# A convolution kernel with expert feed-forward: the coefficient stage rebuilt, four head batches in place of three, and splits moved between engines

## The diff under test

The batches become 0 to 3, 4 to 11, 12 to 19 and 20 to 31. Part of the coefficient arithmetic moves to GpSimd (`gain`), the two amplitude tables are doubled together, and D is added when K leaves PSUM instead of by extra matmuls. TensorE does the first batch's K before it picks the experts' rows, then six instead of nine matmuls of `WARM_UP`. Head 0's window is loaded in two pieces. `w_lo` is formed on VectorE in four pieces instead of on GpSimd in one. The angles and sines of the batches after the second, which all stood before step 0, now stand behind steps 2 and 5. The loop begins at step 10 instead of 6.

```diff
-BATCHES = ((0, 8), (8, 24), (24, H))
+BATCHES = ((0, 4), (4, 12), (12, 20), (20, H))
...
-WARM_UP = 9
+WARM_UP = 6
...
+            def store_k(n):
+                first, last = BATCHES[n]
...
+            row = kpad[0:1, :]
+            store_k(0)
             sp.wait_ge(zeros_stored, 16)
-            for p in range(2):
-                sp.wait_ge(first_k_stored[p], 16)
-                load_t(p, p)
-            store_k(0, (2, 3))
+            sp.wait_ge(k_stored[0], 16 * GH)
+            sp.dma_start(t_raw[:, 0, 0:P], bass.AP(row.tensor, row.offset + 1, [[1, P], [1, P]])).then_inc(
+                first_block_loaded, 16)
+            sp.dma_start(t_raw[:, 0, P:], bass.AP(row.tensor, row.offset + 1 + P, [[1, P], [1, L - P]])).then_inc(
+                t_loaded[0], 16)
+            load_t(1, 1)
             for p in range(2):
...
+                if not inner and s in (2, 5, 8):
+                    store_k((s + 1) // 3)
                 if here(s + 2, inner):
                     sp.wait_ge(u_lo_ready, s + 1)
                     load_u(s + 2, p)
                     sp.wait_ge(t_lo_ready, s + 1)
-                    if not inner and s in (0, 1):
-                        sp.wait_ge(first_k_stored[s + 2], 16)
...
+                    elif s + 2 in (4, 12):
+                        sp.wait_ge(k_stored[(s + 2) // 4 // 2 + 1], 16 * GH)
                     load_t(s + 2, p)
...
+            P_.tensor_tensor(imag2, imag, imag, ALU.mult).then_inc(pool_step, 1)
+            P_.tensor_scalar(two_c[:, 0], modes[:, 3], 2.0, None, ALU.mult).then_inc(pool_step, 1)
             pool.wait_ge(const_in_s, 16)
+            P_.tensor_scalar(two_c[:, 1], modes[:, 4], const[:, C_SIGN2:C_SIGN2 + 1], None, ALU.mult).then_inc(pool_step, 1)
+            done += 3
             pool.wait_ge(act_loaded, 16)
             P_.tensor_copy(act_f[:, :], act_i[:, :]).then_inc(pool_step, 1)
+            pool.wait_ge(pool_step, done)
+            P_.tensor_tensor(c_imag[:, :, :], two_c[:, :, :], wide_imag, ALU.mult).then_inc(pool_step, 1)
             pool.wait_ge(pool_step, done + 1)
+            P_.tensor_scalar(pick_e[:, :], act_f[0:ET, :], const[0:ET, C_PART:C_PART + 1], None,
+                             ALU.is_equal).then_inc(pick_ready, 1)
+            pool.wait_ge(rb_loaded, 16)
+            P_.tensor_copy(rb_wide[:, :, :], rb[:, :].rearrange("p (a o) -> p a o", o=1).broadcast_to([ET, 2, P])).then_inc(pick_ready, 1)
+            done += 2
+            pool.wait_ge(real_ready, 1)
+            P_.tensor_tensor(real2, re_, re_, ALU.mult).then_inc(pool_step, 1)
+            P_.tensor_tensor(c_real[:, :, :], two_c[:, :, :], wide_real, ALU.mult).then_inc(pool_step, 1)
+            pool.wait_ge(pool_step, done + 1)
+            P_.tensor_tensor(real2, real2, imag2, ALU.add).then_inc(square_ready, 1)
+            pool.wait_ge(pool_step, done + 2)
+            P_.tensor_tensor(gain[:, 2], c_real[:, 0], c_imag[:, 1], ALU.add).then_inc(pool_step, 1)
+            P_.tensor_tensor(gain[:, 1], c_imag[:, 0], c_real[:, 1], ALU.subtract).then_inc(pool_step, 1)
+            pool.wait_ge(pool_step, done + 3)
+            P_.tensor_scalar(gain[:, 0], gain[:, 2], -1.0, None, ALU.mult).then_inc(pool_step, 1)
+            done += 5
+            pool.wait_ge(pool_step, done)
+            pool.wait_ge(inv_a2_ready, 1)
+            P_.tensor_tensor(gain[:, :, :], gain[:, :, :],
+                             inv_a2[:, :].rearrange("p (a h) -> p a h", a=1).broadcast_to([P, 3, H]),
+                             ALU.mult).then_inc(gain_ready, 1)
...
+            def decays(first, last, done):
+                hs = slice(first, last)
+                for n in range(5):
+                    w = 1 << n
+                    sides = slice(0, 2) if n < 4 else slice(1, 2)
+                    count = sides.stop - sides.start
+                    base = decay[:, sides, hs] if n == 0 else pw[:, sides, n, hs]
+                    pool.wait_ge(pool_step, done)
+                    if n < 4 and first == 0:
+                        whole = decay[:, :, :] if n == 0 else pw[:, :, n]
+                        P_.tensor_tensor(pw[:, :, n + 1], whole, whole, ALU.mult).then_inc(pool_step, 1)
+                        done += 1
+                    P_.tensor_tensor(
+                        amp[:, sides, hs, w:2 * w], amp[:, sides, hs, 0:w],
+                        base.rearrange("p a (h o) -> p a h o", o=1).broadcast_to([P, count, last - first, w]),
+                        ALU.mult).then_inc(amp_c_ready if n == 4 else pool_step, 1)
...
+            done = decays(*BATCHES[0], done)
+            hs = slice(*BATCHES[0])
+            pool.wait_ge(sin_ready, 2)
+            pool.wait_ge(amp_c_ready, 1)
+            P_.tensor_tensor(amp_c[:, hs], amp_c[:, hs], sin_c[:, hs], ALU.mult).then_inc(table_ready, 1)
...
-            P_.tensor_tensor(w_lo[:, :, 0:L], w_raw[:, :, :], w_hi[:, :, 0:L].bitcast(f32), ALU.subtract).then_inc(w_ready, 1)
-            decays(*BATCHES[1])
+            done = decays(*BATCHES[1], done)
             pool.wait_ge(t_lo_ready, 1)
             split_t(1, 1)
-            decays(*BATCHES[2])
             def split(h, p, inner):
                 split_u(h, p)
                 split_t(h, p)
-            steps(pool, split, 2, H)
+            split(2, 0, False)
+            done = decays(*BATCHES[2], done)
+            split(3, 1, False)
+            split(4, 0, False)
+            done = decays(*BATCHES[3], done)
+            steps(pool, split, 5, H)
...
             sines(0)
+            for p in range(2):
+                split_u(p, p, 16)
+            act.wait_ge(w_loaded, 16)
+            for j in range(J):
+                A.activation(w_hi[:, j, 0:L], w_raw[:, j], ACT.Copy).then_inc(w_hi_ready, 1)
             act.wait_ge(picked, 2)
             A.activation(lora_b[0:3 * E * R, :], pick_ps[0:3 * E * R, :], ACT.Copy, scale=SCALING).then_inc(lora_b_hi, 1)
+            act.wait_ge(first_block_loaded, 16)
+            A.activation(t_hi[:, 0, 0:P], t_raw[:, 0, 0:P], ACT.Copy).then_inc(first_block_hi, 1)
+            act.wait_ge(t_loaded[0], 16)
+            A.activation(t_hi[:, 0, P:], t_raw[:, 0, P:], ACT.Copy).then_inc(t_hi_ready, 1)
+            split_t(1, 1, 16)
             A.activation(lora_b[LORA_K - 2:LORA_K, :], b_raw[LORA_K - 2:LORA_K, :], ACT.Copy).then_inc(lora_b_hi, 1)
             act.wait_ge(picked, 3)
             A.activation(w_hi[:, :, L:], pick_a_ps, ACT.Copy).then_inc(w_hi_ready, 1)
-            act.wait_ge(w_loaded, 16)
-            A.activation(w_hi[:, :, 0:L], w_raw[:, :, :], ACT.Copy).then_inc(w_hi_ready, 1)
-            k_out(0, (2, 3))
-            for p in range(2):
-                split_t(p, p, 16)
             sines(1)
-            sines(2)
...
-                if not inner and s in (2, 4):
-                    k_out(s // 2, (2, 3))
+                if not inner and s in (2, 5):
+                    sines((s + 4) // 3)
...
+            t_e = did(V.tensor_tensor(em1[:, :], ex_q[:, 0], ex_2k[:, 0], ALU.mult))
+            dve.wait_ge(square_ready, 1)
+            V.reciprocal(inv_a2[:, :], tmp[1][:, :]).then_inc(inv_a2_ready, 1)
             dve.wait_ge(decay_ready, 1)
...
+            t_n = did(V.tensor_tensor(cos_less_one, decay[:, 0], cos1[:, :], ALU.mult))
+            t_i = did(V.tensor_tensor(tmp[5][:, :], decay[:, 0], half[:, 1], ALU.mult))
             after(t_e)
             t_e = did(V.scalar_tensor_tensor(em1[:, :], ex_2k[:, 0], -1.0, em1[:, :], ALU.add, ALU.add))
-            after(t_f)
-            t_f = did(fine_whole(hs))
+            dve.wait_ge(gain_ready, 1)
+            after(t_i)
+            t_p = did(V.tensor_tensor(prod[:, 1], gain[:, 1:3], pair(tmp[5]), ALU.mult))
             after(t_e)
...
+            t_n = did(V.tensor_tensor(tmp[6][:, :], cos_less_one, em1[:, :], ALU.add))
+            after(t_n)
+            t_n = did(V.tensor_tensor(prod[:, 0], gain[:, 0:2], pair(tmp[6]), ALU.mult))
+            after(t_n)
+            t_p = did(V.tensor_tensor(coef[:, :, :], prod[:, 0], prod[:, 1], ALU.add))
...
             def sides(n):
                 hs = slice(*BATCHES[n])
                 c = coef[:, :, hs].rearrange("p a (h o) -> p a h o", o=1).broadcast_to([P, 2, hs.stop - hs.start, FINE])
-                if n:
-                    dve.wait_ge(sin_ready, 2 * n + 1)
-                    dve.wait_ge(amp_c_ready, n + 1)
-                    V.tensor_tensor(amp_c[:, hs], amp_c[:, hs], sin_c[:, hs], ALU.mult).then_inc(table_ready, 1)
-                dve.wait_ge(sin_ready, 2 * n + 2)
-                dve.wait_ge(amp_f_ready, n + 1)
+                dve.wait_ge(sin_ready, 2 * n + 1)
                 after(t_p)
                 link(V.tensor_tensor(sin_f[:, :, hs], sin_f[:, :, hs], c, ALU.mult))
                 link(V.tensor_tensor(sin_f[:, 0, hs], sin_f[:, 0, hs], sin_f[:, 1, hs], ALU.add))
+                dve.wait_ge(amp_c_ready, n + 1)
```

(184 more changed lines are left out.)

249 lines of the change are left out of this document (74 added, 175 removed).

## The program it belongs to

```python
mask = (jnp.arange(Lq) < length[:, None]).astype(u.dtype)
u_m = u * mask[:, None, :]
dt = jnp.exp(log_dt)
A = -jnp.exp(log_A_real) + 1j * A_imag
dtA = A * dt[:, None]
P = dtA[:, :, None] * jnp.arange(length, dtype=jnp.float32)
Cs = Cc * (jnp.exp(dtA) - 1.0) / A
K = 2.0 * jnp.einsum('hn,hnl->hl', Cs, jnp.exp(P)).real
y = causal_convolution(u_m, K)        # by rfft and irfft of length 2 * Lq
y = (y + u_m * D[:, None]) * mask[:, None, :]

# feed-forward with 4 active experts of rank 8, on the last axis of y (512)
base = jnp.einsum('bth,oh->bto', y, W_base) + b_base
z = jnp.einsum('bth,erh->bter', y, lora_A[active])
contribs = jnp.einsum('bter,eor->bteo', z, lora_B[active]) * SCALING
logits = jnp.einsum('bth,eh->bte', y, router_W)[..., active] + router_b[active]
alpha = jax.nn.softmax(jnp.log(domain_prior[active] + EPS) + logits, axis=-1)
out = x + base + jnp.einsum('bteo,bte->bto', contribs, alpha)
```

## Baseline

| | |
|---|---|
| Time, median of 3 runs | 214.87 us (214.1 to 215.21) |
| Span of the profiled execution | 211.8 us, 4437 instructions |
| Busy: PE, PEld | 191.8 us (91%), 180.6 us (85%) |
| Busy: DVE, ACT, POOL | 130.7 us (62%), 98.8 us (47%), 105.0 us (50%) |
| Chain that ended last | PE 77%, DVE 17%, issue 1%, ACT 1%, DMA 1% |

### Profiler output for the unedited kernel

One profiled execution on the slowest core, in us unless ns is written; L12 is line 12 of the kernel. 1 busy time (PEld: TensorE's weight loads), 2 busy tenths in 40 slices (PEclk: granted clock), 3 DMA queues, 4 the chain that ended last, 5 costly groups with the idle time before them and its releaser, 6 DMA issues.

```text
span 211.8 us, 4437 instructions
## 1 busy us (share of the span) xinstructions
PE 191.8 (91%) x1303; PEld 180.6 (85%) x1303; DVE 130.7 (62%) x363; ACT 98.8 (47%) x278; POOL 105.0 (50%) x118
## 2 busy tenths in 40 slices
PE   0688709979999999999999999999999999999992
PEld 0465609979999999999999999999999999999991
DVE  4999996866465555546556655556555555555653
ACT  2552233544454555555555555555555555555331
POOL 3789958804444444444444444444444444544000
PEclk9999955999999999999999999999999999999999
DMA  3900804306737565565565565565666665566332
GB/s 99 336 34 10 239 4 149 102 0 199 197 111 243 164 212 183 196 206 185 202 194 197 203 197 194 193 199 199 200 192 195 193 204 196 194 198 211 99 110 99
DMA packets 20788, 35.67 MB, mean 168 GB/s; under 512 B 3574, under 2 KB 3990, under 8 KB 20652
## 3 DMA queue, kind: packets, MB, share of 16 engines
q1 hardware_dynamic: 20780, 35.58, 52.6%
HBM read 27.10 MB, written 8.47 MB: 168 GB/s over the span
## 4 chain that ended last, share of the span: by engine, by line
PE 77%; DVE 17%; issue 1%; ACT 1%; DMA 1%; DVEq 0%
PE ffn_ps L841 44%; PE conv_ps L827 26%; PE ffn_ps L856 4%; DVE ang_c L581 3%; PE zt_ps L851 2%; DVE sin_f L670 1%; DVE amp_f L672 1%; DVE amp_c L666 1%; DMA modes<-modes_in 1%; DVE o_sb L729 1%; DVE ang_c L584 1%; DVE ang_f L602 1%; DVE c L758 1%; DVE ang_c L590 1%; ACT c_hi L472 1%
## 5 line engine op out<-in xcount | busy, mean ns | idle before, releaser
L331 POOL TENSOR_TENSOR u_lo<-u_raw,u_hi 128x512 fp32r<-128x512 f32 x32 | 41.4, 1295 | 80.2 <-ACT u_hi L398 80.2
L841 PE MATMUL ffn_ps<-w_hi,c_hi 128*128 128x292 f32 (+1 forms) x256 | 78.7, 307 | 0.2 <-DVE o_sb L729 0.2
L841 PE MATMUL ffn_ps<-w_hi,c_lo 128*128 128x292 f32 (+1 forms) x256 | 74.2, 290 | 0.0
L841 PE MATMUL ffn_ps<-w_lo,c_hi 128*128 128x292 f32 (+1 forms) x256 | 73.9, 289 | 0.0
L841 PEld LDWEIGHTS ffn_ps<-w_hi,c_hi 128*128 128x128 f32 x256 | 48.6, 190 | 0.5 <-issue 0.3
L841 PEld LDWEIGHTS ffn_ps<-w_lo,c_hi 128*128 128x128 f32 x256 | 48.7, 190 | 0.0
L841 PEld LDWEIGHTS ffn_ps<-w_hi,c_lo 128*128 128x128 f32 x256 | 48.5, 189 | 0.0
L335 POOL TENSOR_TENSOR t_lo<-t_raw,t_hi 128x512 fp32r<-128x512 f32 x31 | 40.4, 1303 | 4.2 <-DVE t_lo L717 2.0
L760 DVE TENSOR_TENSOR c_lo<-c,c_hi 128x512 fp32r<-128x512 f32 x32 | 22.2, 692 | 27.6 <-ACT c_hi L472 27.6
L827 PE MATMUL conv_ps<-u_hi,t_lo 128*128 128x512 f32 (+3 forms) x128 | 27.1, 335 | 5.9 <-DVE t_lo L717 5.9
L402 ACT ACTIVATE t_hi<-t_raw 128x512 fp32r<-128x512 f32 x32 | 20.2, 630 | 19.5 <-DMA t_raw<-kpad 19.5
(11 more groups left out here) (144 smaller groups left out, 205.7 us busy)
## 6 DMA issues: line engine op xcount, KB each, us to landing
u_raw<-u_in SPq DMA_DIRECT2D x32, 256.0 KB, 3.1
t_raw<-kpad SPq DMA_DIRECT2D x32, 256.0 KB, 3.7
x_sb<-x_in SPq DMA_DIRECT2D x32, 256.0 KB, 3.1
out<-o_sb SPq DMA_DIRECT2D x32, 256.0 KB, 2.0
w_raw<-wt_in SPq DMA_DIRECT2D x1, 1024.0 KB, 7.3
la<-la_in SPq DMA_DIRECT2D x1, 256.0 KB
lb<-lb_in SPq DMA_DIRECT2D x1, 256.0 KB
const<-const_in SPq DMA_DIRECT2D x1, 160.5 KB, 2.4
```

Of the source, the lines that this page charges most:

```text
L331: P_.tensor_tensor(u_lo[:, p], u_raw[:, p], u_hi[:, p].bitcast(f32), ALU.subtract).then_inc(u_lo_ready, 1)
L841: mm = nc.tensor.matmul(ffn_ps[:, p, bank, 0:cols.stop - cols.start], cc[:, p, j * P:(j + 1) * P], w[:, j, cols], start=(n == 0 and j == 0 ...
```

## A guess before measuring

TensorE's 5.31 us step from the fourth convolution on was taken to bound the kernel; stalls of 9.5 us less 7.5 saved at the start made it 2 us slower: 216.8 us, range 210.5 to 219.5.

## On the chip

The changed kernel took 230.3 us (median of 4 runs, 227.75 to 235.04) against 214.49 us for the kernel before (213.73 to 215.21): ratio 1.07, 95% interval 1.062 to 1.0779. Ratios here leave out slow runs, those over 1.5% above the fastest of their kernel: one of these four (235.04 us), without which the median is 229.53, and two of the run further down in which late sines became copies, whose other two took 227.88 and 228.69 us. The profiled execution took 229.53 us, with a span of 227.7 us, 15.9 us more than before.

What follows compares the result with a forecast made beforehand.

Steps and rivals of the forecast that it cites:

- an earlier start: Start up to the fourth convolution: it comes near 40 us instead of 47.56, 7.5 us saved.
- breaks in the rhythm: Steps 2/3 and 5/6: late angles, sines, table loads and tables idle TensorE, stalls put at 9.5 us in sum.
- The forecast's own stalls: TensorE idle 2.5 us for eight heads, 3.3 for twelve, and about 2 us each behind steps 3 and 6.
- TensorE's rhythm of 5.31 us sets the end: From the fourth convolution to the end TensorE hardly idles; only the rhythm's start and whether it is broken count.
- The first convolution hardly earlier, at 25.5 us: Start: picking the experts' rows from about 17 to 23 us, then six warm-up matmuls of 2.7 us in all.
- The fourth convolution 7.5 us earlier: Start: fourth convolution near 40 us, with the first mask product waiting for angles and splits on VectorE.
- Angles, sines and Exp loads make z late: Steps 2/3 and 5/6: z ready at 11.3 us, wanted at 8.84; idle 2.5 us, 3.3 for the twelve-head batch.
- The products' wait for the tables: Behind steps 3 and 6: K products wait for `sides`, done after VectorE's late c_lo, about 2 us each.
- No price for the clock: Steps behind the new breaks: the sum of stalls held no term for a slower TensorE clock.
- the old 5.9 us wait: Start of the kernel before: wait for t_lo, expected to go together with the half-clock stretch behind it.
- Later steps undisturbed: Steps after the breaks: stalls counted only at steps 2/3 and 5/6 and behind steps 3 and 6.

## Afterwards

### Why the prediction was wrong

The forecast was 216.8 us with a range of 210.5 to 219.5, slower by 2 us: an earlier start worth 7.5 us, against breaks in the rhythm worth 9.5. The kernel took 230.3 us against 214.49. The direction was right, and so were the places of the breaks; their size was not. By the profiles the change cost 16.0 us and not 2. Of the 14 us between, 4.0 are a slower clock that the forecast left at nothing, 3.2 the waits of the K products (7.2 us for 4), 2.8 later steps, and 2.4 a saving that was put too high. (The forecast's own stalls, 2.5 + 3.3 + 2 + 2, also add up to 9.8 and not 9.5.)

**Main cause of the outcome.** The coefficient work of the third and fourth batch now lies inside steps 2 to 8, where VectorE, ScalarE and GpSimd already work in a chain that lasts nearly a step. TensorE idles there, then runs at a lower granted clock. This cost 21.1 us between the fourth and the fourteenth convolution, against the 5.1 us that the earlier start had saved. No single undo shows all of it. With three links of it undone together (K products one step behind their tables, GpSimd's splits held while VectorE makes the tables, K stores issued behind the loads) the kernel took 218.03 us, ratio 1.0149, instead of 1.07: 5.5 of the 7 points came back.

- *TensorE's rhythm of 5.31 us sets the end, so only its start and its breaks count.* Right. From the fourteenth convolution on the two kernels differ by a constant 16.0 us.
- *The first convolution hardly earlier, at 25.5 us, because the experts' rows are now picked behind the first K.* Right in mechanism: it began at 26.38 us, 0.9 later than forecast and 2.4 later than the 24.00 of before. Picking ran from 17.68 to 23.7, then six warm-up matmuls 2.9 us, though head 0's window had been split by 23.6.
- *The fourth convolution 7.5 us earlier.* Too much: 5.1 us. VectorE's table operations for the second batch were stretched already (1.52 and 1.25 us where 0.42 and 0.29 are free of GpSimd), and TensorE waited 1.5 us for them at 35 us. The saving was in the main the postponed angles: with these put back ahead of step 0 the third convolution began at 42.75 us, 5.8 us later than in the changed kernel and 2.1 later than in the kernel before.
- *Angles, sines and Exp loads make z late, 2.5 and 3.3 us of idle.* Right in sum: residual and z together 2.5 us at head 3 (0.8 + 1.7) and 3.5 at head 6 (1.5 + 2.0), though the angles of eight heads took 2.0 us and not 2.75, and at head 6 they were not the only reason. With all angles and sines back ahead of the first step, TensorE still waited 2.3 us there for z, for SyncE issued K stores ahead of the next loads and ScalarE stood idle for 2.7 us before it could split `u_raw`. What the table loads cost depends on the rest. With the late sines replaced by copies, which takes the loads away, the ratio was 1.0562 instead of 1.07, intervals overlapping; with the products one step behind their tables the same copies took the kernel from 225.81 to 221.41 us, intervals apart; on top of the three undone links they moved the ratio only from 1.0149 to 1.0132, intervals overlapping. When Exp came earlier, a GpSimd split in its place stretched the subtraction of `z_rows` to 1.07 us instead of 0.20.
- *The products' wait for the tables, about 2 us each.* The mis-sized term: 3.45 and 3.75 us. The prediction gave no row for the four table operations. For eight heads they took 3.4 us where 1.4 is their time without GpSimd beside them, because GpSimd split the next head's u and t in the same microseconds. With those splits held the operations took 1.4 us, the two waits 2.5 us together, and the kernel 224.5 us, ratio 1.0458 instead of 1.07. The order by itself did no harm: the kernel before with its third batch's tables made behind step 3, right ahead of their products, kept its time (ratio 0.9963), with four operations at 0.29 to 0.42 us, no split over them and a wait of 0.7.
- *No price for the clock.* The missing term, and the largest. After gaps of 3.45 and 3.75 us the next steps ran at a mean granted clock of 0.75 and 0.66 and took 6.92 and 7.78 us where 5.39 and 5.29 were the time before: 4.0 us. With the splits held the first of these was 5.39 again, at full speed, and the second 6.77. The prediction itself had named the half clock behind the old 5.9 us wait as a saving, and did not ask whether the new waits bring it back.
- *Later steps undisturbed.* Not so: the step of head 9 took 6.99 us and that of head 12 6.47, 2.8 us more than before. In step 8 SyncE issued the stores of K ahead of the next loads, and ScalarE, in its order, waited 2.5 us for `u_raw` before it could do the Exp. In head 12's step it waited 1.95 us for `t_raw`; why that load came late stays open.

The Trainium skill, SBUF — State Buffer, "Who interferes with whom", says that a VectorE instruction with two SBUF inputs contends with a GpSimd instruction that reads SBUF, and calls the ports they share an exclusive lock, where the order of issue decides who blocks. The trace agrees: the table operation begun at 50.58 beside a split that ran from 50.40 to 51.78 ended at 52.06, 0.3 us behind it, and the mask product, one of whose inputs is in PSUM, kept its 0.68 to 0.69 us throughout.

The sum that the traces give: waits 13.3 us, slow clock in the two steps behind them 4.0, later steps 2.8; that is 20.1 of 21.1. Head 6's step also held the K products of the fourth batch, 1.3 us, which the kernel before did not have at that place. How much of the 21.1 the angles' own 2.0 and 2.7 us on VectorE make, once all links are undone, stays open; with the sines' table loads gone as well as the three links undone, ratio 1.0132, the residual's waits of 0.8 and 2.4 us were the largest left.

### What to carry to other kernels

Work that leaves the start for the steady state must fit into the slack of the chain between two steps on every engine, not into the idle share of one: VectorE was busy 62% of the span and still had no 2 us to give behind c_lo. Price an operation that will run beside another engine by a row in which both ran, look at the trace for stretched instances of it (a 128x256 table operation took 1.51 us already in the kernel before, and 0.42 with the splits held back), and price gaps on TensorE with the slower step behind them: behind those of 3.3 us and more in these steps half speed followed each time, and behind some of 2.2 to 2.6. The row from the kernel before:

```profile
41.65 1.51 DVE L670 TENSOR_TENSOR sin_f<-sin_f,coef 128x256 f32<-128x256 f32 x1
```

A single undo here gave back little more than a third at best, because each wait hid the next; undo the links together before judging any of them.

### What the runs showed of the hardware

- VectorE's TENSOR_TENSOR on two SBUF tiles, 128x128, took 0.29 us alone and 1.23 to 1.27 us beside a GpSimd split of 1.3 to 1.4 us; 128x256 took 0.42 and 1.48 to 1.52.
- In the changed kernel, waits of 1.7 and 2.0 us on TensorE left its granted clock alone; waits of 3.3 to 4.7 us, here and in the other runs, were followed by half speed (1.2 GHz) for several microseconds. In between it went both ways: behind a wait of 2.40 us the granted clock stayed at 1.00 in one run and was 0.57 over the next 4 us in another. So the length of one wait does not settle it.
- A table load took 1.28 us, and Exp began right at its end (45.87 + 1.28, Exp at 47.16). The Trainium skill, ScalarE: Activation LUTs, "What ACT_TABLE_LOAD costs", counts a drain of about 1.38 us on top of the 1283 ns. Here the load began 0.02 us after the end of the copy ahead of it, so this trace shows the load alone; the measurement decides.
